# Channels-first input by DMA, states over 60 steps, and token sums finished by VectorE from PSUM

**Profile.** The page is one execution under the profiler, slowest core; times in us unless marked ns, Lnnn a source line. Parts: engine busy times, 40 slices in busy tenths (PEclk is TensorE's granted clock), DMA queues, the critical chain, the costliest instruction groups (busy, mean ns, idle before and its releaser), DMA issues. The chain is left out here.

```text
span 1444.9 us, 27670 instructions
## 1 busy us (share of the span) xinstructions
PE 1233.9 (85%) x8580; PEld 894.0 (62%) x8580; DVE 1092.1 (76%) x1958; ACT 1109.0 (77%) x2048; POOL 1112.9 (77%) x1098
## 2 busy tenths in 40 slices
PE   5203253999999999999999999999999999999997
PEld 3102122777766777767677776777767776777775
DVE  2789868998699969996999789986999698930000
ACT  2777753888778878887888888787888788976665
POOL 0577764888789878997799878987898798965654
PEclk9555555999999999999999999999999999999999
DMA  7274522434144414342344224441434144400000
GB/s 243 66 233 146 180 56 59 106 100 101 38 113 98 111 34 108 105 107 51 82 123 102 77 58 112 106 100 38 116 99 102 35 110 101 110 4 12 2 1 11
DMA packets 92815, 128.42 MB, mean 89 GB/s; under 512 B 9211, under 2 KB 87356, under 8 KB 92660
## 3 DMA queue, kind: packets, MB, share of 16 engines
q1 hardware_dynamic: 86100, 116.09, 31.4%
q10 hardware_dynamic: 6560, 10.49, 2.2%
HBM read 122.70 MB, written 3.84 MB: 88 GB/s over the span
## 5 line engine op out<-in xcount | busy, mean ns | idle before, releaser
L1182 POOL TENSOR_TENSOR fa<-fa 128x375 f16<-128x375 f32 x512 | 448.4, 884 | 171.4 <-ACT fa L755 171.1
L560 PE MATMUL O<-w_hi,fa 128*128 128x256 f16 x3072 | 576.1, 273 | 1.6 <-POOL fa L1182 1.6
L1027 DVE TENSOR_TENSOR_SCAN V<-decay,V 128x375 f32<-128x375 f32 x512 | 476.8, 931 | 74.4 <-ACT decay L730 74.4
L1170 POOL TENSOR_TENSOR y<-y,hs 128x750 f32<-128x750 f32 x256 | 426.5, 1666 | 79.1 <-DVE hs L1037 73.0
L753 ACT ACTIVATE fa<-Z,hb_s,zs 128x375 f32<-128x375 f32 x512 | 342.5, 669 | 139.2 <-PE Z L546 127.8
L560 PE MATMUL O<-w_lo,fa 128*128 128x256 f16 x1536 | 418.9, 273 | 0.0
L755 ACT ACTIVATE fa<-Z,hb_s,zs 128x375 f16<-128x375 f32 x512 | 343.2, 670 | 2.7 <-PE O L560 2.7
L560 PEld LDWEIGHTS O<-w_hi,fa 128*128 128x128 f16 x3072 | 300.9, 98 | 62.9 <-POOL fa L1182 4.1
L730 ACT ACTIVATE decay<-dl,chan_s 128x374 f32<-128x374 f32 x512 | 281.9, 609 | 0.9 <-DVE dl L948 0.7
L1037 DVE TENSOR_TENSOR hs<-crow,V 128x375 f32<-128x375 f32 x512 | 273.3, 534 | 0.3
L1021 DVE TENSOR_TENSOR V<-brow,V 128x375 f32<-128x375 f32 x512 | 269.1, 526 | 5.0 <-DMA brow<-bc_kept 4.7
(11 more groups left out here) (161 smaller groups left out, 992.5 us busy)
## 6 DMA issues: line engine op xcount, KB each, us to landing
brow<-bc_kept SPq DMA_DIRECT2D x256, 187.5 KB, 3.1
crow<-bc_kept SPq DMA_DIRECT2D x256, 187.5 KB, 3.0
x_tok<-in_x SPq DMA_DIRECT2D x22, 250.0 KB
fa<-in_w ACTq DMA_DIRECT2D x4, 1024.0 KB, 5.9
w_hi<-in_w ACTq DMA_DIRECT2D x3, 1024.0 KB, 6.3
w_lo<-in_w ACTq DMA_DIRECT2D x3, 1024.0 KB, 7.9
out<-fa SPq DMA_DIRECT2D x8, 375.0 KB
w_hi<-in_w SPq DMA_DIRECT2D x2, 1024.0 KB, 10.1
```

Of the source, the lines that this page charges most:

```text
L560: last = mm(O[:, b, cols], hp[hq][:, s % HR, t * P:t * P + 128], w2p[wp][:, e, j, :], start=(j == 0 and n == 0 and t != 1), stop=(j == HJ ...
L1027: v.tensor_tensor_scan(drv[:, h, :], decay[:, n % DR, h, :], drv[:, h, :], 0.0, ALU.mult, ALU.add).then_inc(S["scan_done"], 1)
L1170: g.tensor_tensor(y[:, :, :], y[:, :, :], hs[:, n % SL, :, :], ALU.add).then_inc(S["y_added"], 1)
L1182: g.tensor_tensor(hp[1][:, s % HR, 0:T], h32[:, s % HR, :], hp[0][:, s % HR, 0:T], ALU.subtract).then_inc(S["lo_done"], 1)
```

**Starting point.**

| | us |
|---|---|
| median of 3 runs | 1441.1 (1440.41 to 1441.65) |
| the profiled execution, its own time | 1446.67 |
| span of its profile | 1444.9 |
| TensorE busy | 1233.9 (85%) |
| VectorE busy | 1092.1 (76%) |
| ScalarE busy | 1109.0 (77%) |
| GpSimd busy | 1112.9 (77%) |

**Computes.**

```python
def _L0_tok_ref(x, ln_gamma, ln_beta, W, b):
    h = x.reshape(B, T // RF, C * RF)
    mu = jnp.mean(h, axis=-1, keepdims=True)
    var = jnp.mean(jnp.square(h - mu), axis=-1, keepdims=True)
    h = (h - mu) * jax.lax.rsqrt(var + EPS) * ln_gamma + ln_beta
    h = jnp.einsum('btf,ef->bte', h, W) + b
    return jax.nn.relu(h)
...
    def step(h, xt):                     # the mixer, on _layernorm(h)
        d_t, b_t, c_t, u_t = xt
        h = h * jnp.exp(d_t[:, :, None] * A_T[None]) + b_t[:, None, :] * u_t[:, :, None]
        y = jnp.einsum('bdn,bn->bd', h, c_t)
        return (h, y)
...
    out = (y + u * D_param[None, None, :]) @ W_out.T
...
    h = jax.nn.relu(jnp.einsum('td,edh->eth', x_flat, W1) + b1[:, None, :])   # the experts
    expert_out = jnp.einsum('eth,ehd->etd', h, W2) + b2[:, None, :]
    combined = jnp.einsum('te,etd->td', weights, expert_out)
...
h = _L0_tok_ref(...)
h = h + _L0_attn_ref(_layernorm(h, axis=-1), ...)
h = h + _L0_ffn_ref(_layernorm(h, axis=-1), ...)
```

**Modification.** The host gives a second input, x with channels first (x_t); the tiles that feed the token matmul are loaded from it, and rows of x are loaded in halves only for mean and variance. The mean is taken out by the weights (each column of the weights less its mean over the inputs), so the matmul acts on x as it is; VectorE multiplies its sums in PSUM by rstd and adds a bias row, in one operation, and takes the relu in another, into one of two h0 buffers. Normalisation of x, its transposes, its copy, the bias matmul, ScalarE's relu and the copy to h0 are gone. States are spread over 60 steps from step -4, so that the next batch's states begin while the last steps of the batch before run; chores, loads and GpSimd's additions get other steps. In the prologue GpSimd's second power of each weight scale is done once at the end.

```diff
-AT_STATE, STATE_STEPS = 0, 56
-
-AT_X, AT_TOK, AT_T1 = (13, 24, 35), (23, 27, 37), (32, 40, 46)
-AT_BC, AT_DELTA, AT_U = 47, (48, 49), (51, 53)
...
-AT_OUT, AT_T2, AT_GATE = (59, 60), (67, 68), 70
-TURN = 72
...
+AT_STATE, STATE_STEPS, EARLY = -4, 60, 6
+
+AT_TOK, AT_T1 = (21, 26, 31), (34, 38, 43)
+AT_BC, AT_DELTA, AT_U = 44, (46, 47), (49, 51)
...
+AT_OUT, AT_T2, AT_GATE = (58, 59), (63, 65), 67
+TURN = 70
...
+X_HALVES, X_VAR, X_POWER = (1, 3, 5, 7, 9, 11), 12, 21
+TOK_SUM, H_STATS, H_ROWS = (14, 17, 20), (15, 18, 21), (17, 21, 24)
...
+def at_add(n):
+
+    return at_state(n) + (3 if n < 3 else 1 if n >= NS - 3 else 2)
...
+        h0 = [sb(f"h0{n}", [P, NT, D]) for n in range(2)]
...
+            def load_turned(b, j):
+
+                if j == 0:
+                    sp.wait_ge(S["tap_done"], KC * DH * b)
+                else:
+                    sp.wait_ge(S["tok_psum"], NT * b + j)
+                sp.dma_start(xT0_s, x_t[b, j]).then_inc(S["xT_in"], 16)
...
-                pe.wait_ge(S["xhat0_ready"], NT * b + j + 1)
-                x_rows, _, bank = place(b, j, s)
+            def tokens(b, j):
+                turned, bank = place(b, j)
+                pe.wait_ge(S["xT_in"], 16 * NT if isinstance(b, int) and b == 0 else 16 * (NT * b + j + 1))
                 for k in range(FK):
-                    last = nc.tensor.transpose(bank[:, k * P:(k + 1) * P], x_rows[:, k * 128:(k + 1) * 128],
-                                               ident[0:P, 0:P])
-                last.then_inc(S["xT0_psum"], 1)
...
-                mm(bank[0:P, 0:D], one.broadcast_to([1, P]), tokb_s, start=True, stop=False)
...
+            for k in range(FK):
+                last = mm(C[:, 0:D], ones, tokw_s[:, k, :], start=(k == 0), stop=(k == FK - 1))
+            last.then_inc(S["mean_psum"], 1)
...
-                fn(h0n[:, j, :], place(b, j, s)[2][0:P, 0:D], ACT.Relu).then_inc(S["h0n_ready"], 1)
...
-                    fn(h0[:, :, :], h0n[:, :, :], ACT.Copy).then_inc(S["h0_ready"], 1)
...
+            def token_sum(b, par, j):
+
+                dve.wait_ge(S["tok_psum"], NT * b + j + 1)
+                if j == 0:
+                    dve.wait_ge(S["xrstd_ready"], b + 1)
...
+                v.scalar_tensor_tensor(out=h0[par][:, j, :], in0=place(b, j)[1][0:P, 0:D], scalar=xrs[:, j:j + 1],
+                                       in1=tokb_r[:, :], op0=ALU.mult, op1=ALU.add).then_inc(S["tok_out"], 1)
+
+            def token_relu(b, par, j):
+
+                dve.wait_ge(S["tok_out"], NT * b + j + 1)
+                v.tensor_scalar(h0[par][:, j, :], h0[par][:, j, :], 0.0, None, ALU.max).then_inc(S["h0n_ready"], 1)
...
+            for k in range(FK):
+                last = v.scalar_tensor_tensor(out=tokw_s[:, k, :], in0=C[:, 0:D], scalar=-1.0 / (D * RF),
+                                              in1=tokw_s[:, k, :], op0=ALU.mult, op1=ALU.add)
+            last.then_inc(S["tokw_ready"], 1)
```

More of the change, by code:

```diff
@@ L88, in timeline @@
         parts.append((f + 1, s + TURN - 64, left > 1))
-    if left > 1 and s + TURN >= 128:
+    if left > 1 and s + TURN >= 128 - EARLY:
         parts.append((f + 2, s + TURN - 128, False))
@@ L146, in build @@
         i_w = sb("i_w", [128, 2, E])
-        fb = sb("fb", [128, E])
-        ih = sb("ih", [128, E])
-        sh = sb("sh", [128, E])
+        gates = sb("gates", [128, NT, E])
+        gsc = gates[0:P, :, :]
+        fb, ih, sh = [gates[:, n, :] for n in range(3)]
         zs = sb("zs", [128, E])
@@ L173, in build @@
         hrow = sp_s[0:P, 1, 0:D]
-        x_tok = sb("x_tok", [P, D * RF])
+        x_tok = sb("x_tok", [P, D])
         xT0_s = xu[:, KC - 1:]
-        h0n = sb("h0n", [P, NT, D])
         xT1 = sb("xT1", [128, DH, T])
[L179 to L182, removed]
+        stx = sb("stx", [P, RF, 6])
+        mvx = sb("mvx", [P, NT, 2])
+        xve = sb("xve", [P, NT])
+        xrs = sb("xrs", [P, NT])
+        stn = sb("stn", [P, 6])
+        mvn = sb("mvn", [P, 2])
+        ven = sb("ven", [P, 1])
+        rsn = sb("rsn", [P, 1])
         st = sb("st", [P, NT, 6])
@@ L232, in place @@
             if isinstance(b, int) and b == 0:
[L233 to L236, removed]
+                return hs[:, j, :, :].rearrange("p h t -> p (h t)")[:, 0:FK * P], V[:, j, :]
+            return xT0_s, C[:, :]
+        first_rows = [z[0:P, :, :].rearrange("p h t -> p (h t)")[:, 0:RF * D] for z in (sp_s, y, dl)]
         def spare(b, s):
@@ L300, in _, with load_x @@
         def _(sp):
[L301 to L304, removed]
+            def load_x(b, k):
+                sp.wait_ge(S["x_step"], 9 * b - 3 + 3 * (k // RF) + k % RF)
+                sp.dma_start(x_tok[:, :], x_v[b, k // RF, :, (k % RF) * D:(k % RF) * D + D]).then_inc(S["x_in"], 16)
+            def load_turned(b, j):
[4 more added lines that the diff above has]
+                sp.dma_start(xT0_s, x_t[b, j]).then_inc(S["xT_in"], 16)
             def load_weights(t):
@@ L331, in batch @@
                     row(b, par, 1, n)
[L332 to L337, removed]
+                    for j in range(NT):
+                        if ahead and n == LOAD_T[j]:
+                            load_turned(b + 1, j)
+                    for k in range(NT * RF):
+                        if ahead and k < NT * RF - 1 and n == LOAD_X[k]:
+                            load_x(b + 1, k + 1)
+                        if ahead > 1 and k == NT * RF - 1 and n == LOAD_X[k]:
+                            load_x(b + 2, 0)
                     if stored and n == STORE:
@@ L343, in store @@
                 sp.dma_start(out_v[b], acc).then_inc(S["out_done"], 16)
-            for j in range(NT):
-                load_x(0, j)
             for n, (dst, src) in enumerate(consts):
+                if n == N_TOK // 16:
+                    for j in range(NT):
+                        sp.dma_start(first_rows[j], x_v[0, j]).then_inc(S["x_in"], 16)
+                    for j in range(NT):
+                        sp.dma_start(place(0, j)[0], x_t[0, j]).then_inc(S["xT_in"], 16)
                 sp.dma_start(dst[tuple(slice(None) for _ in dst.shape)], src).then_inc(
@@ L375, in transposes, with turn_tokens @@
                 return last
-            def turn_x(b, j, s=0):
-                pe.wait_ge(S["xhat0_ready"], NT * b + j + 1)
-                x_rows, _, bank = place(b, j, s)
+            def tokens(b, j):
+                turned, bank = place(b, j)
+                pe.wait_ge(S["xT_in"], 16 * NT if isinstance(b, int) and b == 0 else 16 * (NT * b + j + 1))
                 for k in range(FK):
-                    last = nc.tensor.transpose(bank[:, k * P:(k + 1) * P], x_rows[:, k * 128:(k + 1) * 128],
-                                               ident[0:P, 0:P])
-                last.then_inc(S["xT0_psum"], 1)
-            def tokens(b, j, s=0):
-                _, turned, bank = place(b, j, s)
-                pe.wait_ge(S["xT0_ready"], NT * b + j + 1)
-                mm(bank[0:P, 0:D], one.broadcast_to([1, P]), tokb_s, start=True, stop=False)
-                for k in range(FK):
-                    last = mm(bank[0:P, 0:D], turned[:, k * P:(k + 1) * P], tokw_s[:, k, :], start=False,
+                    last = mm(bank[0:P, 0:D], turned[:, k * P:(k + 1) * P], tokw_s[:, k, :], start=(k == 0),
                               stop=(k == FK - 1))
                 last.then_inc(S["tok_psum"], 1)
-            def turn_tokens(b, j, s=0):
-                _, turned, bank = place(b, j, s)
+            def turn_tokens(b, j):
+                turned, bank = place(b, j)
                 if not (isinstance(b, int) and b == 0):
@@ L453, in behind @@
             def behind(b, s):
-                bank = spare(b, s)
+                bank = C[:, :]
                 for n, tiles in enumerate(((0, 1), (2,))):
@@ L592, in _ @@
             for k in range(FK):
[L593 to L596, removed]
+                mm(C[0:P, 0:D], bet_s[:, k:k + 1].broadcast_to([128, P]), tokw_s[:, k, :], start=(k == 0), stop=False)
+            mm(C[0:P, 0:D], one.broadcast_to([1, P]), tokb_s, start=False, stop=True).then_inc(S["beta_psum"], 1)
+            pe.wait_ge(S["ones_ready"], 1)
+            pe.wait_ge(S["tokw_ready"], 1)
             pe.wait_ge(S["tokb_ready"], 1)
-            pe.wait_ge(S["tokw_ready"], 1)
+            for k in range(FK):
+                last = mm(C[:, 0:D], ones, tokw_s[:, k, :], start=(k == 0), stop=(k == FK - 1))
+            last.then_inc(S["mean_psum"], 1)
+            pe.wait_ge(S["tokw_ready"], 2)
             for j in range(NT):
@@ L609, in _ @@
                 ahead_out(0, -t)
-            for t in range(TURN):
+            for t in range(-EARLY, TURN):
                 chore(0, t)
@@ L833, in _ @@
             fn(a_s[:, :, :], a_s[:, :, :], ACT.Copy, scale=-1.0).then_inc(S["a_ready_neg"], 1)
[L834 to L837, removed]
             square_weights(0)
@@ L889, in done @@
                 dve.wait_ge(S["dve_step"], base[0] + n)
```

(167 more changed lines are left out.)

103 lines of the change are left out of this document (36 added, 67 removed).

**Predicted.** From about 250 us TensorE was taken to set the pace. Removed work and waits of 5.6 to 7.3 us a phase, taken as 5 us, gave 30 us over six phases: 1411 us, range 1394 to 1430.

**Effect.** Slower: a run takes 1.4% more time than it did.

The changed kernel takes 1463.55 us (median of 4 runs, 1457.43 to 1465.29), the kernel before 1441.38 us beside it (4 runs): a ratio of 1.0145, 95% interval 1.0113 to 1.0176, so 1.5% slower. The prologue did not change: the first expert matmul into O starts at 254.75 us before and at 254.62 us after. All of the loss lies behind that.

What follows compares the result with a forecast made beforehand.

Steps and rivals of the forecast that it cites:

- bias matmuls (1.4 us a phase): TensorE, each phase with a token layer: three bias matmuls, six records at 0.24 us, go, 1.4 us less.
- transposes (1.6 to 3.3 us): TensorE, per phase: twelve transposes go, at most 0.28 us each, about half when pipelined, 1.6 to 3.3 us less.
- the forecast's third part: TensorE's wait for the normalised x goes: 5.1 us in two phases, 2.6 us a phase.
- the hazard: VectorE empties the bank in its own order, can delay the next chore; so 5 us taken of 5.6 to 7.3.
- Its slower case: VectorE's token sums wait amid states, GpSimd's additions and decays slip: phase 2 us longer, about 1455 us; slower 0.08.
- VectorE's wait for the output projection: VectorE, 6 us a batch: no longer delays states that start four steps earlier, so its work still fits.
- about even: VectorE trades normalising x for sum and relu, at about equal cost.
- The prologue came out even, as taken: Prologue, half clock, paced by VectorE: mean matmuls and weight correction offset removed normalisation and transposes; zero, give or take 5 us.

**Why the prediction was wrong.**

**The main cause.** The changed kernel took 1463.6 us where 1411 us were forecast and 1441.4 us measured before, because its chores on TensorE stand ahead of the moment at which VectorE delivers, and TensorE's clock halves behind these stops: with only the steps of the late chores moved, and all work kept, it took 1429.7 us. The longest stop came once in each of six batches: TensorE stood 4.0 to 4.5 us until VectorE had read the third token sum out of the shared PSUM bank. Behind one of them the next 3.4 us ran at 0.51 of the full clock, that is at 1.2 instead of 2.4 GHz; behind another 18 expert matmuls that take 1.97 us took 3.73 us. With sixty useless matmuls in the place of that stop, and VectorE nearly as late as before, the kernel took 1443.7 us, 20 us less. The full-clock time lost between 250 and 1300 us, (1 - granted clock) x length, was 6 us before, 27 us after the change and 7.5 us with the useless matmuls. The Trainium skill, page "TensorE: Matmul & The Clock Gate", Part 1, says that the array's clock passes at half rate until activity releases it, and at full rate after; the trace agrees, with 0.51 behind the stop of 4.5 us and 1.00 behind a like stretch of 4.0 us filled with matmuls.

**The removed work was there.** The forecast took bias matmuls (1.4 us a phase) and transposes (1.6 to 3.3 us) off TensorE. Both went. Where neither late chore was left, with the token turns up to three steps and the chores at a batch's end one step later, 318 expert steps fit into the stretch from 400 to 1150 us where the kernel before had 313: 150.9 us a phase for 153.4, 2.5 us less, and 1429.7 us in all, 15 us under the kernel before as measured beside it (1444.9 us). TensorE's waits in that stretch were alike (28.6 us, and 25.8 us before), so the work removed comes to about 2.9 us a phase, an estimate from these figures, just under the 3.0 to 4.7 us of the forecast. That kernel was just inside the forecast range of 1394 to 1430 us; the forecast's third part, the 2.6 us a phase that TensorE had waited for normalised x, did not come as a gain, since waits for GpSimd (17.0 us over the whole pipeline) and for normalised tokens (8.1 us) took its place.

**The step that failed.** The forecast saw the hazard, "VectorE now empties the bank in its own order and can hold up the next chore", and allowed about 1 us a phase for it (5 us taken of 5.6 to 7.3 us). It was 4.5 us of standing and, worse, the clock: a phase grew by 5 us where it was to shrink by 5 us. The three sums stand at states 14, 17 and 20 of VectorE's order, state 20 is scheduled at step 33, and TensorE wants the bank back at step 34. The rows of the kernel before showed the clock at 1.00 with stops of at most 1.9 us at the like chore; they gave no reason to think that it would hold through a longer one, and the forecast priced a stop at its length only. Its slower case (token sums waiting in the middle of states, a phase 2 us longer, 1455 us, a chance of 0.08) saw that the sums come late, but charged it to GpSimd's additions and the decays slipping and not to TensorE's clock, and at less than half of the 5 us.

**The end of the batch was overlooked.** Turns of the residual rows, gates and the turn of the gate weights came 3 to 4 steps earlier, the output projection ahead of them only one. TensorE asked for the residual rows 7.8 us behind the projection, for 14.6 us before, and VectorE had them ready at 9.8 us. TensorE had waited 2.2 us in six batches for the rows; now 11.8 us, and 8.1 us for the gates, with a half clock behind these stops too (0.83 on average from 700 to 710 us, behind one of 2.0 us). Moving these chores one step later alone gave 1447.0 us, 17 us less. The forecast spoke of VectorE's wait for the output projection and not of what TensorE asks of VectorE there.

**VectorE's work was not about even.** The forecast took sum and relu as about even with the normalisation of x. They took 0.48 and 1.48 us a tile, where the normalisation had taken 0.89 us: 3.2 us a batch more. Yet leaving the relu out alone gave only 7 us (1456.4 us): TensorE still stood up to 3.8 us for the third sum, which VectorE reaches behind a fixed wait for GpSimd's rstd (one over the standard deviation). Only with the token turns moved as well did it count, 16 us (1429.0 us against 1445.2 us).

**The price of the stop itself.** With the token turns up to three steps later the stop was gone, and the time, 1445.2 us, was no better than with the stop filled by useless matmuls (1443.7 us). The prologue ended 4.9 us later with the later turns (259.2 us for 254.3 us), so by these two runs the 26.5 us of standing cost only a few us by themselves; the rest came back as short waits elsewhere. What then holds a phase at 153.8 us (312 expert steps between 400 and 1150 us) is not one engine: less VectorE work and later chores at the end each took 16 us off. Both together were not run, and how their gains add stays open.

**What held.** The prologue came out even, as taken: the experts start at 254.6 us for 254.8 us. The spread of the states seems to have helped where no token layer runs beside it, though no run changed it alone: the phase with the last mixer went from 141.0 us (1165.70 to 1306.67 us on TensorE's timeline) to 132.9 us (1191.46 to 1324.35 us). That is 8 us won which the forecast did not have.

**What to carry to other kernels.**

When a chore on TensorE has to wait for another engine, price the stop by its length and by the clock behind it, and read from the trace how long the stops are through which the clock has held. Take the deadline of a buffer's release from the consumer's order in the program and the arrival from the producer's timeline; a margin of one step in the program was not enough here, and moving two groups of chores by one to three steps was worth 34 us. Before crediting a removed wait, ask which wait comes next: the two places had 46 us of waits and most of the 27 us of lost clock, and moving both returned 34 us.

**What the runs showed of the hardware.**

VectorE's in-place relu of 125x256 fp32 took from 0.28 to 3.27 us for the same shape. GpSimd's timeline of the changed kernel, beside the relu that ran from 600.46 to 603.73 us:

```profile
600.40 1.51 POOL L1206 TENSOR_TENSOR y<-y,hs 128x750 f32<-128x750 f32 x1
601.88 1.70 POOL L1218 TENSOR_TENSOR fa<-fa 128x375 f16<-128x375 f32 x2
605.54 1.78 POOL L1206 TENSOR_TENSOR y<-y,hs 128x750 f32<-128x750 f32 x1 [1.96 <-DVE hs L1061]
```

The relu ended 0.15 us after the first three of these operations of GpSimd, which ran one behind the other; the one of 0.28 us, at 617.83 us, ran while GpSimd did nothing. VectorE's operations that read PSUM kept their time (0.47 to 0.48 us for the sums). That the relu waited for GpSimd is read from these times and was not tried by itself. The Trainium skill, page "GPSIMD Engine Reference", section "Specifications", says that GpSimd's SBUF interfaces are shared with VectorE, with contention for VectorE's instructions in a two-port mode or with two SBUF inputs. The relu has one input, and no run shows in which mode it ran; its 3.27 us against 0.28 us fit the first case.

Sixty matmuls that nothing reads took 3.52 us on TensorE in a place where it would have stood, and the kernel ran 1.4% faster for them.
